# Second attention of a two-layer block: stacked queries and masked keys laid out by 8-row transfers in place of selector matmuls

**Profiler page.** How to read it: one execution, slowest core, us unless ns; L and a number is a source line. 1 busy time by engine, 2 the same in 40 slices (tenths; PEclk the granted TensorE clock), 3 DMA queues, 4 the chain that set the end, 5 groups by cost and what they waited for, 6 DMA issues and landing times.

```text
span 1254.9 us, 18666 instructions
## 1 busy us (share of the span) xinstructions
PE 1044.2 (83%) x5872; PEld 769.5 (61%) x5872; DVE 772.4 (62%) x1557; ACT 626.7 (50%) x960; POOL 513.7 (41%) x469
## 2 busy tenths in 40 slices
PE   4889434947899970489999999999999996799996
PEld 3777323837899970355555555555555546688885
DVE  5685022535556535578879887888788855244427
ACT  6215102546565541436666666666666664344431
POOL 3203763157545456252222344444453206343343
PEclk9999766998999995699999999999999998899999
DMA  6851222035444427000000000000000105233334
GB/s 236 312 247 51 98 90 70 0 114 193 132 133 126 132 93 318 0 1 1 1 1 1 12 28 22 31 25 25 25 26 14 51 1 167 83 105 102 102 125 194
DMA packets 41597, 109.37 MB, mean 87 GB/s; under 512 B 6232, under 2 KB 23384, under 8 KB 40856
## 3 DMA queue, kind: packets, MB, share of 16 engines
q1 hardware_dynamic: 28560, 71.79, 16.7%
q0 software_dynamic: 11808, 32.37, 7.0%
q10 hardware_dynamic: 1152, 4.19, 0.8%
HBM read 73.87 MB, written 52.42 MB: 101 GB/s over the span
## 4 chain that ended last, share of the span: by engine, by line
PE 71%; DVE 12%; issue 6%; another core or an unknown queue 3%; ACT 3%; POOL 2%; DMA 2%; DVEq 0%; ACTq 0%; SPq 0%; POOLq 0%
PE psum L794 11%; PE psum L815 10%; PE psum L803 8%; PE psum L511 5%; PE psum L513 4%; PE psum L512 4%; PE psum L597 4%; PE psum L599 4%; PE psum L598 4%; DVE work_f L1656 2%; PE psum L583 2%; PE psum L608 2%; DVE x L1508 2%; PE psum L828 1%
## 5 line engine op out<-in xcount | busy, mean ns | idle before, releaser
L1656 DVE TENSOR_REDUCE work_f<-psum 128x1 f32<-128x512 f32 x512 | 348.1, 688 | 73.6 <-PE psum L794 68.7
L1177 ACT ACTIVATE work_f<-psum 128x1024 f32<-128x1024 f32 x256 | 251.7, 1026 | 60.0 <-PE psum L803 58.0
L478 POOL TENSOR_TENSOR work_r<-work_f,const 128x512 fp32r<-128x512 f32 x128 | 129.1, 1038 | 281.3 <-ACT work_f L1155 281.3
L794 PE MATMUL psum<-work_r 128*128 128x512 f32 x512 | 221.0, 439 | 10.2 <-DVE work_f L1656 6.1
L431 POOL DMA_INDIRECT yk<-yb,dest x134 | 128.8, 961 | 155.7 <-ACT yb L1034 128.0
L794 PEld LDWEIGHTS psum<-work_r 128*128 128x128 f32 x512 | 95.9, 189 | 142.3 <-DVE work_f L1656 117.1
L803 PE MATMUL psum<-work_r 128*128 128x512 f32 x512 | 162.7, 400 | 0.8 <-ACT work_f L1177 0.8
L815 PE MATMUL psum<-work_f 128*32 128x512 f32 x1024 | 136.9, 607 | 0.1
L424 POOL DMA_INDIRECT xg<-xn,slot x112 | 108.7, 970 | 31.8 <-issue 30.4
L597 PE MATMUL psum<-wexp,xbh 128*128 x268 | 105.1, 392 | 18.1 <-POOL wexp L500 12.3
L803 PEld LDWEIGHTS psum<-work_r 128*128 128x128 f32 x512 | 95.3, 190 | 23.5 <-ACT work_f L1177 5.7
(11 more groups left out here) (217 smaller groups left out, 2237.7 us busy)
## 6 DMA issues: line engine op xcount, KB each, us to landing
xb<-xg SPq DMA_DIRECT2D x67, 258.0 KB
xg<-in_pad SPq DMA_DIRECT2D x1, 10320.0 KB
yg<-yk SPq DMA_DIRECT2D x20, 512.0 KB, 9.5
stage<-in_moe SPq DMA_DIRECT2D x16, 608.0 KB, 4.4
xg<-in_pad SPq DMA_DIRECT2D x1, 7224.0 KB
stage<-in_moe SPq DMA_DIRECT2D x16, 384.0 KB, 3.4
yg<-yk ACTq DMA_DIRECT2D x8, 512.0 KB, 14.0
yk<-yb,dest POOLq DMA_INDIRECT x134
```

What stands on the lines that cost most here:

```text
L478: ins = nc.gpsimd.tensor_tensor(km[g % 4][:, r, :], ks, head_rows[:, r:r + 1].broadcast_to([P, S]), ALU.mult)
L794: nc.tensor.matmul(psum[:, 1 + i % 2, :], qs[g % 2][:, t * P:(t + 1) * P], km[g % 4][:, r, :], start=True, stop=True).then_inc(b_sn, 1)
L1177: nc.scalar.activation(pt[t % 2][:, 2 * h:2 * h + 2, :], psum[:, 3 + 2 * h:5 + 2 * h, :], ACT.Exp, scale=float(HD) ** -0.5).then_inc(b_ex, 1)
L1656: v.reduce_max(mx[:, s % 2, i:i + 1], psum[:, 1 + i % 2, :], AX.X).then_inc(b_mx, 1)
```

**Old kernel.**

| What | Value |
|---|---|
| Time, median of 3 runs (lowest to highest) | 1264.42 us (1255.27 to 1265.95) |
| Profiled execution: its own time, its span | 1256.8 us, 1254.9 us |
| Busy: TensorE, VectorE, ScalarE, GpSimd | 1044.2, 772.4, 626.7, 513.7 us |
| Row maxima of the scores (L1656) | 512, 688 ns each, 348.1 us |
| Mask multiplications (L478, GpSimd) | 128, 1038 ns each, 129.1 us |
| One selector matmul in the chain of waits (L780, L781, L785, L786) | 0.23 us |
| 900 to 950 us: busy TensorE, VectorE, ScalarE, GpSimd | 49.60, 42.29, 31.89, 24.22 us of 50 |
| Granted TensorE clock, 500 to 550 us; 700 to 1000 us | 0.75; 1.00 |

**Reference program.**

```python
fused = x @ w_qkv.T + b_qkv            # x: layer norm of the tokens
q, k, v = split(fused, [256, 64, 64])
q = q.reshape(B, S, 8, 4, 8).transpose(0, 2, 3, 1, 4)   # group, head, token, column
k = k.reshape(B, S, 8, 8).transpose(0, 2, 1, 3)
v = v.reshape(B, S, 8, 8).transpose(0, 2, 1, 3)
sim = einsum('bgrsd,bgtd->bgrst', q, k) / sqrt(8)
out = einsum('bgrst,bgtd->bgrsd', softmax(sim), v)
out = merge_heads(out) @ w_out.T + b_out
```

**Change tried.** The selector matrices, their matmuls, the two ScalarE copies and the GpSimd multiplications are removed. At the start GpSimd fills the four `km` buffers and the two `qs` buffers once: zeros, with ones in the rows that meet the maxima. SyncE then copies, for each group, each head's 8 rows of keys to their place (4 heads x 3 parts), and the queries likewise: 24 transfers of 8 rows of 512 numbers, on its one queue, counted by two semaphores. The projections of the next batch, in the order queries 0 to 127, keys and values, queries 128 to 255, each take slot 13 of their stage. The input with the selectors and its load are gone.

```diff
@@ -282,14 +276,15 @@
             return isinstance(b, int) and b == 0 and s == NG
 
         def turns(s, following):
-            if following and s == NG - 1:
-                return {"maxima": 1, "project": 4, "stack_k": 7, "stack_q": 10, "outputs": 14}
+            never = QT * R
             if s == NG + 1:
-
-                return {"maxima": 1, "values": 4, "stack_k": 6, "stack_q": 9, "outputs": 14, "project": QT * R}
-            if following and s in (NG - 3, NG - 2):
-                return {"maxima": 1, "stack_k": 5, "stack_q": 9, "outputs": 11, "project": 13}
-            return {"maxima": 1, "stack_k": 5, "stack_q": 9, "outputs": 14, "project": QT * R}
+                return {"maxima": 1, "project": never, "values": 4, "outputs": 14}
+            if following and NG - 3 <= s < NG:
+                return {"maxima": 1, "project": 13, "values": never, "outputs": 11}
+            return {"maxima": 1, "project": never, "values": never, "outputs": 14}
+
+
+        STACKED = 3 * R * 16
 
         @block.sync
         def _(sp):
@@ -344,13 +339,42 @@
             for b in range(B):
                 load_results(0, b, 0)
                 load_results(0, b, 1)
-                if b == 1:
-                    sp.dma_start(raw_sel[:], sel_in).then_inc(s_raw, 16)
+
+            def stack_keys(u):
+                b, g = u // NG, u % NG
+                if g == 0:
+                    sp.wait_ge(b_lo, 3 * b + (2 if b else 1))
+                if u:
+                    sp.wait_ge(b_kd, u * STACKED)
+                if u < 4:
+                    sp.wait_ge(b_km, u + 3)
+                else:
+                    sp.wait_ge(b_st, 2 * QT * (u - 3))
+                for r in range(R):
+                    for n, part in enumerate((kc_hi, kc_lo, kc_hi)):
+                        row = 32 * r + n * HD
+                        sp.dma_start(km[u % 4][row:row + HD, r, :].bitcast(f32), part[g * HD:(g + 1) * HD, :].bitcast(f32)).then_inc(b_kd, 16)
+
+            def stack_queries(u):
+                b, g = u // NG, u % NG
+                if g % 4 == 0:
+                    sp.wait_ge(b_lo, 3 * b + (3 if g else 1 if b else 2))
+                if u:
+                    sp.wait_ge(b_qd, u * STACKED)
+                if u >= 2:
+                    sp.wait_ge(b_qm, u - 1)
+                else:
+                    sp.wait_ge(b_km, u + 1)
+                for r in range(R):
+                    for n, part in enumerate((qc_hi, qc_hi, qc_lo)):
+                        row, at = 32 * r + n * HD, g % 4 * 32 + r * HD
+                        sp.dma_start(qs[u % 2][row:row + HD, :].bitcast(f32), part[at:at + HD, g // 4, :].bitcast(f32)).then_inc(b_qd, 16)
+
+            for u in range(B * NG):
+                stack_keys(u)
+                stack_queries(u)
 
             def load_weights(n):
-                if n == 0:
-                    sp.wait_ge(b_sq, B * NG)
-                    sp.wait_ge(b_sk, B * NG)
                 if n >= 4:
                     sp.wait_ge(m_wlo, n - 3)
...
                     root(1, b - 1)
             root(1, B - 1)
 
-            def key_copies(b, g):
-                pool.wait_ge(b_ks, b * NG + (g + 1))
-                for r in range(R):
-                    ins = nc.gpsimd.tensor_tensor(km[g % 4][:, r, :], ks, head_rows[:, r:r + 1].broadcast_to([P, S]),
-                                                  ALU.mult)
-                ins.then_inc(b_km, 1)
+            for n in range(2):
+                nc.gpsimd.memset(qs[n].bitcast(u32), 0).then_inc(b_km, 1)
+            for n in range(4):
+                nc.gpsimd.tensor_tensor(km[n], zero[:, 0:1].unsqueeze(2).broadcast_to([P, R, S]),
...
 
 
 
-            def stack_q(g):
-                nc.tensor.matmul(psum[:, 0, :], selq[:, 0, g % 4, :], qc_hi[:, g % NG // 4, :], start=True, stop=False)
-                nc.tensor.matmul(psum[:, 0, :], selq[:, 1, g % 4, :], qc_lo[:, g % NG // 4, :],
-                                 start=False, stop=True).then_inc(b_sq, 1)
-
-            def stack_k(g):
-                nc.tensor.matmul(psum[:, 0, :], selk[:, 0, g % NG, :], kc_hi[:], start=True, stop=False)
-                nc.tensor.matmul(psum[:, 0, :], selk[:, 1, g % NG, :], kc_lo[:],
-                                 start=False, stop=True).then_inc(b_sk, 1)
-
             def scores(b, g, i):
 
...
 
 
 
-                front, back, stacks = not (last and s == NG), s >= 1, not (last and s >= NG - 1)
+                front, back = not (last and s == NG), s >= 1
                 following = not last and s >= 1
                 turn = turns(s, following)
                 for i in range(QT * R):
                     if i == 0:
                         if front:
-                            pe.wait_ge(b_km, b * NG + (s + 1))
+                            pe.wait_ge(b_kd, b * (NG * STACKED) + (s + 1) * STACKED)
+                            pe.wait_ge(b_qd, b * (NG * STACKED) + (s + 1) * STACKED)
                     if front:
                         scores(b, s, i)
...
                             scores_t(b, s - 1, TRANSPOSED.index(i))
                         if i in VALUED:
                             values(b, s - 1, VALUED.index(i))
-                    projects = following and NG - 3 <= s < NG
-                    if i == turn["project"] and projects:
-                        if s < NG - 1:
-
-                            pe.wait_ge(b_on, b * NG + s)
-                        project(s - (NG - 3), b + 1, psum[:, 0, :])
+                    if i == turn["project"]:
+                        pe.wait_ge(b_on, b * NG + s)
+                        project((0, 2, 1)[s - (NG - 3)], b + 1, psum[:, 0, :])
                     if s == NG + 1 and i == turn["values"]:
                         values_by_key(psum[:, 0, :])
-                    if i == turn["stack_k"] and stacks:
-                        if projects and s == NG - 1:
-                            pe.wait_ge(b_hi, b * 3 + 6)
-                            pe.wait_ge(b_lo, b * 3 + 6)
+                    if i == turn["outputs"] and s >= 2:
                         if s == NG + 1:
                             pe.wait_ge(b_va, b + 2)
-                        stack_k(s + 1)
-                    if i == turn["stack_q"] and stacks:
-                        pe.wait_ge(b_ks, b * NG + (s + 2))
-                        stack_q(s + 1)
-                    if i == turn["outputs"] and s >= 2:
-                        if stacks:
-                            pe.wait_ge(b_qs, b * NG + (s + 2))
                         if routes(b, s):
                             pe.wait_ge(m_tot, layers(1, 1))
                         outputs_t(b, s - 2)
                     if routes(b, s) and i == 12:
-                        pe.wait_ge(b_qs, b * NG + (s + 2))
                         prefix(1, 0)
...
             project(0, 0, psum[:, 2, :])
             pe.wait_ge(s_xl, 2 * B + 4)
             project(1, 0, psum[:, 1, :])
-            pe.wait_ge(b_lo, 1)
-            pe.wait_ge(s_wh, 4)
-            stack_k(0)
             pe.wait_ge(b_kv, 1)
             values_by_key(psum[:, 3, :])
-            pe.wait_ge(b_ks, 1)
+            tokens_t(1, B - 1)
             pe.wait_ge(b_lo, 3)
-            stack_q(0)
-            tokens_t(1, B - 1)
-            pe.wait_ge(b_qs, 1)
             stage(0, 0, False)
             logits_by_token(1)
...
                 for k in (2, 3):
                     r = k * T + b * S
                     act.dma_start(yg[0][:, b, k], yk[0][r:r + S, :].rearrange("(p t) h -> p t h", t=QT)).then_inc(m_yg[b], 16)
-            def compact(n, b1, o, at=None):
-
-                act.wait_ge(b_pj, b1 * 3 + ((n if at is None else at) + 1))
+            def compact(n, b1, o, at):
+
+                act.wait_ge(b_pj, b1 * 3 + (at + 1))
+                if not (isinstance(b1, int) and b1 == 0):
+                    if n < 2:
+                        act.wait_ge(b_qd, b1 * (NG * STACKED) - (1 - n) * (NG // 2) * STACKED)
+                    else:
+                        act.wait_ge(b_kd, b1 * (NG * STACKED))
                 if n < 2:
                     nc.scalar.activation(qc_hi[:, n, :], o, ACT.Identity, bias=bq1[:, n:n + 1]).then_inc(b_hi, 1)
                 else:
                     nc.scalar.activation(kv[:], o, ACT.Identity, bias=bq1[:, 2:3]).then_inc(b_kv, 1)
                     nc.scalar.activation(kc_hi[:], o, ACT.Identity, bias=bq1[:, 2:3]).then_inc(b_hi, 1)
 
-            def stack_q(b, g):
-                act.wait_ge(b_sq, b * NG + (g + 1))
-                copy(qs[g % 2], psum[:, 0, :]).then_inc(b_qs, 1)
-
-            def stack_k(b, g):
-                act.wait_ge(b_sk, b * NG + (g + 1))
-                if g >= 1:
-                    act.wait_ge(b_km, b * NG + g)
-                nc.scalar.activation(ks, psum[:, 0, :], ACT.Identity, bias=kone).then_inc(b_ks, 1)
-
             def outputs(b, g):
...
-                    selq[j * 32 + r * HD + d, part, j, 32 * r + slot * HD + d] = 1.0
```

(6 more changed lines are left out.)

**Forecast.** The prediction took each stage to be bound by its chain of TensorE work and VectorE's row maximum, not by SyncE's queue. Stages -4, batch borders -3 and start +4 gave -3 us: 1261 us, range 1248 to 1288.

**After the run.** Change in run time: +8.9%.

The kernel became slower: 1372.37 us (median; 1362.22 to 1377.73), against 1260.84 us (1254.62 to 1265.95) for the kernel before on the same chip. The ratio is 1.0886, 95% interval 1.0854 to 1.0919. The forecast was 1261 us, with 1248 to 1288 as its range. The profiled execution took 1377.38 us, with a span of 1375.6 us.

What follows compares the result with a forecast made beforehand.

Steps and rivals of the forecast that it cites:

- The removed matmuls would pay little: Second attention's stages: removing four selector matmuls saves 0.13 us a stage, not 0.93; 4 us over 30 stages.
- the borders between batches: Three batch borders: perhaps 3 us saved, as stacking no longer follows the key projection inside one stage.
- The price of a transfer: SyncE's queue: 0.44 us an issue, so 24 issues take 10.6 us of a 14 us stage.
- The strongest way to lose: SyncE's queue: 0.65 us an issue, 15.6 us a stage, adds 50 us: 1314 us; slower by over 1%: 0.24.
- Nothing else of the removal mattered: Stages between 530 and 1020 us: ScalarE and GpSimd have idle time, so only the removed matmuls could pay.
- The start: First scores of the second attention: twelve issues take 5.3 us after 529.1, scores come near 537, 4 us later.

**Why the prediction was wrong.**

The main cause, outright: the kernel became 111.5 us slower (1372.4 instead of 1260.8) for two reasons. First, 24 small transfers a group overfill the one queue that issues them: they need 16.1 us of it, and a stage before took 15.0 us on average. With 16 transfers a group, which carry the same number of bytes but not all of the right ones, the kernel took 1316.8 us, 55.6 less. Second, the GpSimd work that was removed had spaced out the second layer's 48 row scatters (indirect transfers that sort rows of tokens by expert). They now follow each other with no other work between them, and while they do the other engines nearly stand still. With the scatters sent three at a time again the kernel took 1317.7 us, 54.7 less. With both undone it took 1262.6 us, 1.0008 times the kernel before (0.9985 to 1.0030).

- **The removed matmuls would pay little: right.** The prediction took 0.13 us a stage instead of the 0.93 us that the four selector matmuls add up to, because the last batch's stage without them was only that much shorter, with a row maximum of 0.70 us in the chain in their place. With 16 transfers a group and the scatters spaced out, a steady stage took 13.95 us from one transpose of the maxima to the next (there is one a stage), against 14.09 us before: 0.14 us. All 31 stages together took 8.9 us less than before; the prediction had 7, with the borders between batches.
- **The price of a transfer: the term that was mis-sized.** The prediction took 0.44 us for the issue of 8 rows within the chip's on-chip memory, from four loads of weights, and so 10.6 us for a group's 24, less than a stage of 14 us. They measured 0.67 us and 16.1 us, more than the stage. The loads were another kind of transfer (128 rows from device memory), and none of the rows that it used showed a small one. With 128 instead of 512 columns moved the kernel still took 1368.1 us and twelve issues 7.96 us; a transfer of 16 rows took 0.57 us, one of 8 rows 0.69. The strongest way to lose that the prediction named, 0.65 us an issue and 1314 us, has the mechanism that happened in the queue: with the scatters spaced out, and the queue as the change left it, the kernel took 1317.7 us. That the two times lie so close is in part luck: the 1314 us counted 32 stages as 14 us before, where they took 15.0 on average, and left out the later start; the profiled execution had 45.1 us from the stages and 15.9 us from the start. The way to lose was not weighed by how close the sum stood to the stage either: 14 us over 24 issues leave 0.58 us each, and the price rested on one row.
- **Nothing else of the removal mattered: the step that failed.** The prediction counted ScalarE's and GpSimd's removed work as free because those engines have idle time. GpSimd's mask multiplications were free as work, but each waited for a group's stacked keys, and the scatters stood behind them in GpSimd's program, three a group. Without them 48 scatters left from 716.8 to 781.9 us, one each 1.27 us, and VectorE did 8.6 us of work in the 70 us from 717 to 787 us instead of 56.5: a hole. That their close succession is at fault, and not the scatters as such, was measured: 48 in a row, each waiting for the landing of the one before, gave 1313.5 us; with the loop of the other engines written out, the succession stayed and so did the time, 1368.6 us. A sign of it stood in the trace before: in the first layer 64 scatters follow each other from 115.9 to 202.7 us, and between 90 and 215 us VectorE waits 33.5 us for what the profile calls remote, as it does in the hole (total, times, longest). No run changed those scatters.

```profile
DVE work_f L1563 <- remote: 17.8, 4, 7.5
DVE x L1305 <- remote: 15.7, 1, 15.7
```

- **The start: right in kind, mis-sized.** It was put 4 us later and measured 16.1 us later (first scores at 548.0 instead of 531.9 us). The prediction counted twelve issues, 5.3 us, behind the queries' low parts at 529.1 us, as if the keys' twelve were out by then. The keys' began only at 530.4 us, and all 24 took 16.1 us. The keys waited for VectorE, whose three small steps before took 3.5 us each while the new fill ran on GpSimd (0.16 to 0.17 us before); no run took the fill away. With 16 transfers a group and the scatters spaced out, the later start and the shorter stages nearly cancelled: the first transpose of the maxima ran 11.7 us later than before, the last 2.8 us later.

On the queue, the Trainium skill, "DMA: Bandwidth & Descriptors", section "Issuing engines are not separate DMA queues", says that a sequencer's time to start a DMA is usually small relative to the DMA itself. This case is an exception to it, for transfers of 16 KB: 0.67 us each to issue, and between 550 and 650 us a DMA share of 0.13 of 16 engines while the issuing queue had no long gap. On the start, the Trainium skill, "SBUF — State Buffer", section "Who interferes with whom", says that a VectorE instruction with two SBUF inputs contends with a GpSimd instruction that reads SBUF, and that in VectorE's two-port modes the one that comes second waits for the other's whole instruction. The steps of 3.5 us beside GpSimd's fills of 3.6 us (four in 14.27 us) agree with such a wait; which mode they ran in the trace does not show.

What stays open is how scatters in close succession hold up VectorE and ScalarE. Between 722 and 752 us the scatters' queue moved 1056 packets and the two queues of instructions none, while the kernel before moved three instruction packets in the same stretch. Packets, MB and share of the 16 engines, first before, then after:

```profile
q0 software_dynamic: 288, 0.79, 7.4%
q8 instruction: 1, 0.02, 0.4%
q14 instruction: 2, 0.02, 0.3%
```

```profile
q0 software_dynamic: 1056, 2.91, 27.5%
q1 hardware_dynamic: 352, 0.36, 6.2%
```

That fits instructions that come late, but it is argued, not shown. VectorE started and stopped six times in the hole, and only two instruction packets landed in it; engines that stand still need few new instructions; and in the kernel before, too, 20 us pass without one (694 to 714 us) while the engines work on. The last part of the hole lies behind the scatters: their last packet was over at 783.0 us, and VectorE and ScalarE went on at 787.1 and 787.2 us.

**What to carry to other kernels.**

Before work is turned into small transfers, count issues per stage on one queue against the stage, at the price of a transfer of that kind; where no row has one, put the limit (stage over issues) beside the guess and weigh the chances by the distance. Before work is removed from an engine that has idle time, see what stands behind it in that engine's program: its waits may be what spaces out the transfers that follow, and a wait for the landing, or for progress of another engine, has to take their place.

**What the runs showed of the hardware.**

- A transfer on SyncE's queue cost 0.67 us to issue whether it moved 8 rows of 512 or of 128 numbers; 16 rows cost 0.57 us. Loads of 128 rows cost 0.44 us in a row of four.
- 48 row scatters issued every 1.27 us cost the kernel some 55 us; the same 48, each issued after the landing of the last (about 3 us apart), cost nothing that shows.
- VectorE's steps on 4 columns took 3.5 us beside GpSimd's fill of 2048 columns, 20 times their usual 0.16 to 0.17 us.
